# Channel mix of an RWKV layer: inputs from turned tokens with two affines in place of differences

## The chip, the cores and the metric

One Trainium2 chip, all 8 cores. Each core works on 4 of the 32 samples with the same program and its own data; nothing is exchanged. The metric is the device time of the slowest core in microseconds, as a median over runs.

## The reference, cut to what matters

A cross attention layer comes first, then an RWKV layer of 256 channels over 64 tokens a sample. The change is in the last part of the second layer, the channel mix:

```python
xc = _ln(x, ln2_w, ln2_b)                       # (x - mean) * rsqrt(var + eps) * w + b
sxc = concat([state[:, 0][:, None], xc[:, :-1]], axis=1) - xc    # token before, less token
xk2 = xc + sxc * fmaa_k
xr2 = xc + sxc * fmaa_r
rr = sigmoid(xr2 @ fWr.T)
kk = square(relu(xk2 @ fWk.T))
x = x + rr * (kk @ fWv.T)
```

The weights `ln2_w`, `ln2_b`, `fmaa_k`, `fmaa_r` are vectors over the 256 channels.

## The kernel before

A core's 4 samples of 64 tokens are 256 tokens, held as two pairs of samples (`PAIR_SAMPLES`, `PAIR_TOKENS`, TT = 2) of 128 tokens each. The 256 channels are two tiles of 128 (CT = 2). Each engine runs a program written out by hand; semaphores order them, and an engine handles its own instructions in the order written.

The stage around the change begins when the output product of the time mix is in PSUM (line 1448). VectorE adds it to `X` (`residual`, L1110), with tokens on the partitions, and takes mean and variance of each token (`moments`, L172 and L174). ScalarE makes 1/std by a logarithm and an exponential (`inverse_std`, L179 and L182). VectorE writes the normalised tokens `xh_channel` (`normalise`, L187). TensorE transposes them into PSUM, so that channels lie on the partitions (`turn`, L195; the banks are `turn2[pair][tile]`), and the affine with `ln2_w` and `ln2_b` writes `xa_channel`: on ScalarE in `affine` (L1255), and for tile 1 of the first pair on VectorE (L1122). `xa_channel` has 65 columns a sample: column 0 is the state, columns 1 to 64 are the tokens, so that columns 0 to 63 are the token before. VectorE takes the difference of both views for both tiles at once into `sx_channel` (`difference`, L1133) and forms `fk` and `fr` = `sx` * weight + `xa` with four instructions a pair (`mixes_of`, L982).

TensorE then runs `key` and `receptance` of the first pair, of the second pair, and three `value` products. Key waits for `fk` tile by tile, receptance for both tiles of `fr`, value for the squares of the keys. ScalarE takes relu of the keys (L1268) and tanh of the receptances (L1271), VectorE squares (L1150), gates and adds (L1156, L1162), and SyncE stores.

`keep_clock(nc, bank, n)` (L147) issues n products of 128x128 by 128x512 in bf16 on a buffer of zeros; nobody reads their result. Eight stand ahead of the first turn and seven between the two turns. The logarithm and the exponential need one table of ScalarE, tanh another; the load of tanh's table is L1265, behind the last affine.

Earlier, in the attention layer, GpSimd scales softmax rows (L400) and behind its ninth group copies the states (L410, L411) and halves the group norm's weights into `gn_half` (L415).

Of the kernel before, what the change touches and what calls it, by code (L numbers as in the profile page):

```python
# [15 lines left out]
ACT = mybir.ActivationFunctionType  # L16

CORES = 8
B_ALL, L, C = 32, 64, 256
B = B_ALL // CORES  # L20
P = 128
# [6 lines left out]
T = B * L  # L28
TT = T // P
CT = C // P  # L30
# [80 lines left out]
class Shared:  # L111


    def __init__(self, nc, es, sb, sem):
        self.psum = es.enter_context(nc.psum_tensor("psum", [P, 8 * 512], FP32))
        self.banks = [self.psum[:, b * 512:(b + 1) * 512] for b in range(8)]
        self.params = sb("params_sb", [P, WIDTH])
        self.X = sb("X", [P, PAIRS, C])
        self.ident = sb("ident", [P, P])
        self.eps = sb("eps", [P, 1])  # L120
        self.idle = sb("idle", [P, 512], BF16)
        self.shift = sb("shift_sb", [P, 2, CT, B])
        self.state = sb("state_sb", [P, CT, HS, B])
        self.norm1 = Norm(sb, sem, "time")
        self.norm2 = Norm(sb, sem, "channel")
        self.gn_half = sb("gn_half", [P, 2, CT])
        self.a = sb("a", [P, CT * HS, B, L])
        self.xx = sb("xx", [P, CT, T])
        self.state_sum = sb("state_sum", [P, CT, B])
        self.constants_ready = sem("constants_ready")  # L130
        self.state_centred = sem("state_centred")
        self.decay_zeroed = sem("decay_zeroed")
        self.low_input = sem("low_input")
        self.low_product = sem("low_product")
# [15 lines left out]
class Norm:  # L150


    def __init__(self, sb, sem, name):
# [13 lines left out]
        self.state_in = sem("state_in_" + name)  # L167
        self.diff_done = sem("diff_done_" + name)

    def moments(self, nc, dve, X, j):  # L170

        nc.vector.bn_stats(self.stat[:, j, :], X[:, j, :]).then_inc(self.stats_done, 1)  # L172
        dve.wait_ge(self.stats_done, j + 1)
        nc.vector.bn_aggr(self.mom[:, j, :], self.stat[:, j, :]).then_inc(self.moments_done, 1)  # L174

    def inverse_std(self, nc, act, eps, j):

# [25 lines left out]
    def affine(self, nc, act, banks, weight, bias, samples, done=0):  # L203

        for c in range(CT):
            act.wait_ge(self.turned, done + c + 1)
            nc.scalar.activation(self.xa[:, c, samples, 1:L + 1], by_sample(banks[c][:, 0:T])[:, samples, :],
                                 ACT.Identity, scale=weight[:, c:c + 1], bias=bias[:, c:c + 1])\
                .then_inc(self.affine_done, 1)
# [8 lines left out]
def by_sample(t):  # L218
    return t.rearrange("p (b l) -> p b l", l=L)
# [34 lines left out]
def attention(nc, sb, sem, shared, dram):  # L254
# [132 lines left out]
    def gpsimd(pool):  # L387
        pool.wait_ge(loaded0[2], 16)
        nc.gpsimd.tensor_copy(ident[:, :], par0("ident")).then_inc(ident_copied, 1)

        def normalise(g, h):

            s = g % 2
            pool.wait_ge(recip_ready, 2 * g + h + 1)
            for q in range(QT):
                n = 2 * h + q
                if g == UNITS - 1 and n == 2 * QT - 1:
                    break
                row = probs[:, g % PROBS, h, q, :]
                nc.gpsimd.tensor_scalar(row, row, recip[:, s, n:n + 1], 1.0, ALU.mult, ALU.mult)\  # L400
                    .then_inc(norm_ready, 1)

        for g in range(UNITS):
            for h in range(2):
                normalise(g, h)

            if g == UNITS // 2 + 1:

                pool.wait_ge(loaded_shift, 16)
                nc.gpsimd.tensor_copy(norm1.xa[:, :, :, 0], shared.shift[:, 1, :, :]).then_inc(norm1.state_in, 1)  # L410
                nc.gpsimd.tensor_copy(shared.norm2.xa[:, :, :, 0], shared.shift[:, 0, :, :])\  # L411
                    .then_inc(shared.norm2.state_in, 1)
                pool.wait_ge(loaded_params, 16)
                at = OFF["gn_w"][0]
                nc.gpsimd.tensor_scalar(shared.gn_half.rearrange("p a c -> p (a c)"),  # L415
                                        shared.params[:, at:at + 2 * CT], 0.5, 0.0, ALU.mult, ALU.add)\
                    .then_inc(shared.constants_ready, 1)

    def vector(dve):
        nc.vector.memset(shared.idle[:, :], 0.0).then_inc(idle_set, 1)  # L420
# [396 lines left out]
def rwkv(nc, sb, sem, shared, dram):  # L817
# [27 lines left out]
    rs = sb("rs", [P, RING, T])  # L845
    spread_copy = sb("spread_copy", [P, 2, T])
    fk, fr = (sb(n, [P, CT, T]) for n in ("fk", "fr"))
    kk = sb("kk", [P, TT, CT * P])
    rr = sb("rr", [P, TT, C])

# [3 lines left out]
             "v_product", "v_taken", "r_product", "r_taken", "ruk_ready", "ruk_summed",  # L854
             "own_ready", "gate_product", "gate_tanh", "gate_ready", "v_spread", "kv_by_dve", "kv_by_pool", "spread_copied", "state_ready",
             "rs_by_pool", "rs_by_dve", "rs_summed", "squared", "group_var", "group_log", "group_rstd",
             "scaled", "gated", "output_product", "residual_added", "affine_by_dve",
             "key_input", "receptance_input", "key_product",
             "key_relu", "key_squared", "receptance_product", "receptance_tanh", "value_product", "value_gated",
             "output_ready", "stored"]  # L860
# [73 lines left out]
    def tiles_by_sample(t):  # L934
        return t.rearrange("p c (b l) -> p c b l", b=B)
# [43 lines left out]
    def vector(dve):  # L979
        def mixed(dst, N, weight, c, done, samples):  # L980

            nc.vector.scalar_tensor_tensor(by_sample(dst[:, c, :])[:, samples, :],  # L982
                                           by_sample(N.sx[:, c, :])[:, samples, :],
                                           vec[weight][:, c:c + 1], N.xa[:, c, samples, 1:L + 1],
                                           ALU.mult, ALU.add).then_inc(done, 1)
# [122 lines left out]
        def residual(b):  # L1108
            dve.wait_ge(S["output_product"], b + 1)
            nc.vector.tensor_tensor(X[:, b, :], output_bank[b], X[:, b, :], ALU.add)\  # L1110
                .then_inc(S["residual_added"], 1)

        residual(0)
        dve.wait_ge(S["residual_added"], 1)
        N2.moments(nc, dve, X, 0)
        residual(1)
        N2.normalise(nc, dve, X, 0)
        dve.wait_ge(S["residual_added"], 2)
        N2.moments(nc, dve, X, 1)

        dve.wait_ge(N2.turned, 2)
        nc.vector.tensor_scalar(N2.xa[:, 1, PAIR_SAMPLES[0], 1:L + 1], by_sample(turn2[0][1][:, 0:P]),  # L1122
                                vec["ln2_w"][:, 1:2], vec["ln2_b"][:, 1:2], ALU.mult, ALU.add)\
            .then_inc(S["affine_by_dve"], 1)

        def difference(b):

            dve.wait_ge(N2.affine_done, 1 if b == 0 else 1 + CT)
            if b == 0:
                dve.wait_ge(S["affine_by_dve"], 1)  # L1130
                dve.wait_ge(N2.state_in, 1)
            samples = PAIR_SAMPLES[b]
            nc.vector.tensor_tensor(tiles_by_sample(N2.sx[:, :, :])[:, :, samples, :],  # L1133
                                    N2.xa[:, :, samples, 0:L], N2.xa[:, :, samples, 1:L + 1],
                                    ALU.subtract).then_inc(N2.diff_done, 1)

        def mixes_of(b):
            dve.wait_ge(N2.diff_done, b + 1)
            for dst, weight, done in ((fk, "fmaa_k", S["key_input"]), (fr, "fmaa_r", S["receptance_input"])):
                for c in range(CT):  # L1140
                    mixed(dst, N2, weight, c, done, PAIR_SAMPLES[b])

        difference(0)
        N2.normalise(nc, dve, X, 1)
        mixes_of(0)
        difference(1)
        mixes_of(1)
        for b in range(TT):
            dve.wait_ge(S["key_relu"], b + 1)
            nc.vector.tensor_tensor(kk[:, b, :], kk[:, b, :], kk[:, b, :], ALU.mult).then_inc(S["key_squared"], 1)  # L1150
# [20 lines left out]
    def scalar(act):  # L1171
# [80 lines left out]
        def affine(b, c):  # L1252

            act.wait_ge(N2.turned, CT * b + c + 1)
            nc.scalar.activation(N2.xa[:, c, PAIR_SAMPLES[b], 1:L + 1],  # L1255
                                 by_sample(turn2[b][c][:, b * P:(b + 1) * P]), ACT.Identity,
                                 scale=vec["ln2_w"][:, c:c + 1], bias=vec["ln2_b"][:, c:c + 1])\
                .then_inc(N2.affine_done, 1)

        N2.inverse_std(nc, act, shared.eps, 0)  # L1260
        affine(0, 0)
        N2.inverse_std(nc, act, shared.eps, 1)
        for c in range(CT):
            affine(1, c)
        act.preload_act_table(ACT.Tanh)  # L1265
        for b in range(TT):
            act.wait_ge(S["key_product"], b + 1)
            nc.scalar.activation(kk[:, b, :], key_bank[b], ACT.Relu).then_inc(S["key_relu"], 1)  # L1268
        for b in range(TT):
            act.wait_ge(S["receptance_product"], b + 1)  # L1270
            nc.scalar.activation(rr[:, b, :], receptance_bank[b], ACT.Tanh, scale=0.5)\  # L1271
                .then_inc(S["receptance_tanh"], 1)

    def tensor(pe):
# [174 lines left out]
                .then_inc(S["output_product"], 1)  # L1449
        shared.keep_clock(nc, banks[4], 8)  # L1450
        N2.turn(nc, pe, turn2[0], ident, [0])
        shared.keep_clock(nc, banks[4], 7)
        N2.turn(nc, pe, turn2[1], ident, [1])

        def key(b):
# [139 lines left out]
```

## Time and profile before

| | us |
|---|---|
| median of 3 runs | 117.31 |
| lowest, highest | 116.76, 119.81 |
| the profiled execution, its own time | 117.86 |
| span of its slowest core (core 6) | 116.1 |
| spans of the other seven cores | 113.7 to 114.5 |

The span runs from a core's first to its last instruction. Of core 6, TensorE is busy 103.1 us of 116.1 (89%), VectorE 86.7 (75%), ScalarE 69.3 (60%), GpSimd 46.3 (40%). The stage that the change touches lies between 101.6 and 112.3 us; on core 0 its instructions stand within 0.03 us of where they stand on core 6. All times below are from the start of core 6's span.

### The profile page before, as it was taken

The page shows a single profiled execution, that of the slowest core. Times are in us where ns is not written, and L with a number is a line of the kernel's source. Part 1 is how long each engine was busy: PE and PEld are TensorE (multiplying, and loading weights), DVE is VectorE, ACT ScalarE, POOL GpSimd, SP SyncE. Part 2 cuts the span into 40 slices and gives each one's busy share as a digit, 9 for nine tenths or more (in the row PEclk, how much of TensorE's full clock was granted, in tenths as well). Part 3 has the DMA queues.
Part 4 walks back from the last instruction along what each step waited for, and adds up shares of the span by engine and source line. Part 5 has one row for each costly group of instructions (what it writes and reads, how often), then busy time and mean ns, then how long its engine had stood idle before and what let it go on. Part 6 is the DMA issues. An engine that isn't in the chain of part 4 may idle for free.

```text
span 116.1 us, 2642 instructions; the slowest of 8 cores (113.7 to 116.1 us)
## 1 busy us (share of the span) xinstructions
PE 103.1 (89%) x931; PEld 67.1 (58%) x934; DVE 86.7 (75%) x214; ACT 69.3 (60%) x214; POOL 46.3 (40%) x94
## 2 busy tenths in 40 slices
PE   5989988999999999999859997899898897899930
PEld 2356665666756665666547645668565472557830
DVE  0346884967987788997694798984999999688650
ACT  4034797989878987999788826143430218526700
POOL 0001066484526667486665000043799972000000
PEclk9999999999999999999999999999999999999997
DMA  2991999940000000000000000000000000000011
GB/s 48 197 215 43 161 272 325 310 159 0 3 6 0 0 0 3 6 0 0 3 6 0 6 0 0 0 0 3 0 0 6 0 0 0 0 0 0 0 50 46
DMA packets 1981, 5.42 MB, mean 47 GB/s; under 512 B 432, under 2 KB 1584, under 8 KB 1840
## 3 DMA queue, kind: packets, MB, share of 16 engines
q1 hardware_dynamic: 1680, 4.91, 15.4%
q10 hardware_dynamic: 288, 0.33, 1.9%
q8 instruction: 8, 0.13, 0.5%
q14 instruction: 5, 0.04, 0.1%
HBM read 4.98 MB, written 0.26 MB: 45 GB/s over the span
## 4 chain that ended last, share of the span: by engine, by line
PE 67%; DVE 10%; POOL 8%; ACT 5%; issue 5%; DVEq 0%; POOLq 0%; ACTq 0%
PE psum L713 13%; PE psum L757 12%; PE psum L147 9%; PE psum L737 8%; POOL rs L976 6%; PE psum L693 3%; PE psum L683 3%; ACT probs L588 3%; PE psum L249 2%; POOL a L955 2%; PE psum L1461 2%; PE psum L1277 2%; DVE s L1074 2%; PE psum L1376 2%; PE psum L1468 1%
## 5 line engine op out<-in xcount | busy, mean ns | idle before, releaser
L400 POOL TENSOR_SCALAR probs<-probs,recip 128x256 f32<-128x256 f32 x63 | 29.2, 482 | 22.7 <-DVE recip L462 22.6
L588 ACT ACTIVATE probs<-psum,neg_max 128x256 f32<-128x256 f32 x64 | 29.7, 479 | 0.0
L456 DVE TENSOR_REDUCE neg_max<-psum 128x4 f32<-128x1024 f32 x16 | 19.5, 1218 | 2.4 <-PE psum L713 2.4
L713 PE MATMUL psum<-cd,qq 64*128 64x256 f32 x128 | 17.9, 395 | 0.6 <-ACT probs L588 0.6
L757 PE MATMUL psum<-pT,z 128*64 128x256 f32 x128 | 17.2, 391 | 1.3 <-DVE pT L486 1.2
L757 PEld LDWEIGHTS psum<-pT,z 128*64 128x64 f32 x128 | 8.2, 136 | 9.3 <-issue 5.0
L588 ACT ACTIVATION_READ_ACCUMULATOR probs<-psum,neg_max 128x1 f32 x64 | 13.5, 210 | 0.0
L737 PEld LDWEIGHTS psum<-ident,probs 64*128 64x128 f32 x256 | 9.5, 138 | 6.6 <-issue 6.1
L713 PEld LDWEIGHTS psum<-cd,qq 64*128 64x128 f32 x128 | 12.0, 186 | 1.7 <-issue 0.7
L976 POOL TENSOR_TENSOR rs<-r,s 128x256 f32<-128x256 f32 x15 | 10.9, 735 | 4.5 <-ACT r L1193 2.8
L147 PE MATMUL psum<-idle 128*128 128x512 bf16 x37 | 11.3, 447 | 1.6 <-DVE idle L420 1.2
L486 DVE COPY pT<-psum 128x512 f32<-128x512 f32 x16 | 10.9, 682 | 2.1 <-PE psum L737 1.9
L737 PE MATMUL psum<-ident,probs 64*128 64x64 f32 x256 | 11.5, 228 | 0.8 <-DVE xa_time L473 0.5
L613 ACT COPY pT<-psum 128x512 f32<-128x512 f32 x16 | 9.4, 588 | 4.2 <-PE psum L737 4.1
L1074 DVE TENSOR_TENSOR_SCAN s<-psum,a 128x256 f32<-128x256 f32 x16 | 10.7, 685 | 0.4
L1376 PE MATMUL psum<-v,params_sb 128*128 128x256 f32 x32 | 9.6, 395 | 1.3 <-DVE a L1065 1.3
L1376 PEld LDWEIGHTS psum<-v,params_sb 128*128 128x128 f32 x32 | 5.6, 189 | 3.9 <-DVE a L1065 3.0
L147 PEld LDWEIGHTS psum<-idle 128*128 128x128 bf16 x40 | 4.1, 113 | 5.8 <-issue 2.2
L948 POOL TENSOR_TENSOR xj<-xj,xa_time 128x256 f32<-128x256 f32 x2 | 1.3, 680 | 13.4 <-DVE xj L1003 13.4
L469 DVE TENSOR_SCALAR qq<-psum,qq_bias 128x256 f32<-128x256 f32 x8 | 3.7, 480 | 4.0 <-PE psum L683 4.0
L1065 DVE TENSOR_TENSOR a<-psum,k 128x252 f32<-128x252 f32 x12 | 4.9, 409 | 1.9 <-PE psum L1376 1.6
L1277 PE MATMUL psum<-xj,params_sb 128*128 128x256 f32 x24 | 6.3, 383 | 0.0
(142 smaller groups left out, 149.7 us busy)
## 6 DMA issues: line engine op xcount, KB each, us to landing
params_sb<-params_dram SPq DMA_DIRECT2D x1, 3408.0 KB, 14.8
cd<-ctx_dram SPq DMA_DIRECT2D x2, 256.0 KB, 7.2
params_sb<-params_dram SPq DMA_DIRECT2D x1, 322.5 KB, 7.5
params_sb<-params_dram ACTq DMA_DIRECT2D x1, 260.0 KB, 5.9
X<-x_dram SPq DMA_DIRECT2D x1, 256.0 KB, 3.6
out_dram<-X SPq DMA_DIRECT2D x2, 128.0 KB, 2.9
params_sb<-params_dram ACTq DMA_DIRECT2D x1, 65.0 KB, 3.5
state_sb<-state_dram SPq DMA_DIRECT2D x1, 32.0 KB, 2.9
```

Of the source, the lines that this page charges most:

```text
L147: nc.tensor.matmul(bank[:, :], self.idle[:, 0:P], self.idle[:, :], start=True, stop=True)
L400: nc.gpsimd.tensor_scalar(row, row, recip[:, s, n:n + 1], 1.0, ALU.mult, ALU.mult)\
L456: nc.vector.tensor_reduce(neg_max[:, g % 2, :], both_scores(g), mybir.AxisListType.X, ALU.max, negate=True)\
L486: nc.vector.tensor_copy(row_half(g, 1), blocks(turned[1])).then_inc(pT_by_dve, 1)
L588: nc.scalar.activation(probs[:, g % PROBS, h, q, :], scores(g, h)[:, q * C:(q + 1) * C], ACT.Exp, bias=neg_max[:, s, n:n + 1], accum_out=s ...
L613: nc.scalar.copy(row_half(g, 0), blocks(turned[0])).then_inc(pT_by_act, 1)
L713: ins = nc.tensor.matmul(scores(g, h)[:, q * C:(q + 1) * C], qq[HALF[h], m, v, q * P:(q + 1) * P], cd[HALF[h], m, :], start=True, stop=True)
L737: ins = nc.tensor.transpose(blocks(turned[r])[:, (h * QT + k) * QT + q, :], probs[rows, g % PROBS, h, q, k * P:(k + 1) * P], ident[rows, r ...
L757: ins = nc.tensor.matmul(acc[m % 2][HALF[h]], z[:, m, k, 2 * v + h, :], pT[:, g % 2, h, k, :], start=v == 0 and k == 0, stop=v == HP - 1 a ...
L976: nc.gpsimd.tensor_tensor(rs[:, n % RING, :], r[:, c, :], s[:, n % RING, :], ALU.mult)\
L1074: nc.vector.tensor_tensor_scan(s[:, n % RING, :], factors.rearrange("p b l -> p (b l)"), a[:, n, :, :].rearrange("p b l -> p (b l)"), 0.0, ...
L1376: nc.tensor.matmul(spread_bank(n), spread[:, t, :], v1[:, c, :], start=True, stop=True)\
```

## The change

The token before is scaled as it was, but the token itself comes straight from PSUM with an affine of its own. With m a weight, xa + (before - xa) * m = before * m + xa * (1 - m), and xa * (1 - m) = xh * (ln2_w * (1 - m)) + ln2_b * (1 - m). So:

- GpSimd computes `keep` = 1 - m for both weights and both tiles, and `kept_affine` = `ln2_w` * keep and `ln2_b` * keep, with one and four small instructions behind `gn_half`.
- `difference` and `mixes_of` go. `keep_token(b, m, c)` on VectorE writes `kept` = xh * scale + bias, 128 columns from PSUM, for pair b, weight m (0 key, 1 receptance) and tile c; `mix_in(b, m, c)` makes `fk` or `fr` = before * m + `kept`, with one instruction of 128 columns. Seven of the eight `kept` pieces are VectorE's, one (pair 0, key, tile 1) is ScalarE's.
- `moments` is split. The second pair's bn_stats stands ahead of the first normalise, its bn_aggr right behind it; ScalarE's logarithm and exponential of the second pair stand ahead of the first affine.
- The second normalise stands ahead of the first keep and mix.
- The two affines of the second pair on ScalarE are apart, the second one waiting for VectorE's fourth keep.
- The table load for tanh stands behind the first relu.
- Three idle products in place of seven lie between the two turns.

```diff
@@ gpsimd, behind gn_half
+                at = OFF["fmaa_k"][0]
+                nc.gpsimd.tensor_scalar(shared.keep.rearrange("p m c -> p (m c)"),
+                                        shared.params[:, at:at + 2 * CT], -1.0, 1.0, ALU.mult, ALU.add)\
+                    .then_inc(shared.keep_ready, 1)
+                pool.wait_ge(shared.keep_ready, 1)
+                for m in range(2):
+                    for part, name in enumerate(("ln2_w", "ln2_b")):
+                        nc.gpsimd.tensor_tensor(shared.kept_affine[:, m, part, :], shared.keep[:, m, :],
+                                                shared.par(name), ALU.mult).then_inc(shared.keep_ready, 1)
@@ vector
+        def keep_token(b, m, c):
+            tokens = PAIR_TOKENS[b]
+            nc.vector.tensor_scalar(kept[:, m, c, tokens], turn2[b][c][:, tokens],
+                                    shared.kept_affine[:, m, 0, c:c + 1], shared.kept_affine[:, m, 1, c:c + 1],
+                                    ALU.mult, ALU.add).then_inc(S["kept_by_dve"], 1)
+
+        def mix_in(b, m, c):
+            dst, weight, done = ((fk, "fmaa_k", S["key_input"]), (fr, "fmaa_r", S["receptance_input"]))[m]
+            samples, tokens = PAIR_SAMPLES[b], PAIR_TOKENS[b]
+            nc.vector.scalar_tensor_tensor(by_sample(dst[:, c, tokens]), N2.xa[:, c, samples, 0:L],
+                                           vec[weight][:, c:c + 1], by_sample(kept[:, m, c, tokens]),
+                                           ALU.mult, ALU.add).then_inc(done, 1)
+
         residual(0)
         dve.wait_ge(S["residual_added"], 1)
         N2.moments(nc, dve, X, 0)
         residual(1)
+        dve.wait_ge(S["residual_added"], 2)
+        N2.statistics(nc, X, 1)
         N2.normalise(nc, dve, X, 0)
-        dve.wait_ge(S["residual_added"], 2)
-        N2.moments(nc, dve, X, 1)
-
-        dve.wait_ge(N2.turned, 2)
+        N2.aggregate(nc, dve, 1)
+
+        dve.wait_ge(shared.keep_ready, 5)
+        dve.wait_ge(N2.state_in, 1)
+        dve.wait_ge(N2.turned, CT)
         nc.vector.tensor_scalar(N2.xa[:, 1, PAIR_SAMPLES[0], 1:L + 1], by_sample(turn2[0][1][:, 0:P]),
                                 vec["ln2_w"][:, 1:2], vec["ln2_b"][:, 1:2], ALU.mult, ALU.add)\
             .then_inc(S["affine_by_dve"], 1)
...
-        difference(0)
         N2.normalise(nc, dve, X, 1)
-        mixes_of(0)
-        difference(1)
-        mixes_of(1)
+        dve.wait_ge(N2.affine_done, 1)
+        keep_token(0, 0, 0)
+        dve.wait_ge(S["kept_by_dve"], 1)
+        mix_in(0, 0, 0)
+        dve.wait_ge(S["affine_by_dve"], 1)
+        dve.wait_ge(S["kept_by_act"], 1)
+        mix_in(0, 0, 1)
+        for c in range(CT):
+            keep_token(0, 1, c)
+        for c in range(CT):
+            dve.wait_ge(S["kept_by_dve"], 2 + c)
+            mix_in(0, 1, c)
+
+        dve.wait_ge(N2.turned, 2 * CT)
+        keep_token(1, 0, 1)
+        dve.wait_ge(N2.affine_done, 2)
+        keep_token(1, 0, 0)
+        dve.wait_ge(S["kept_by_dve"], 5)
+        mix_in(1, 0, 0)
+        dve.wait_ge(N2.affine_done, 3)
+        mix_in(1, 0, 1)
+        for c in range(CT):
+            keep_token(1, 1, c)
+        for c in range(CT):
+            dve.wait_ge(S["kept_by_dve"], 6 + c)
+            mix_in(1, 1, c)
@@ scalar
-        N2.inverse_std(nc, act, shared.eps, 0)
+        for b in range(TT):
+            N2.inverse_std(nc, act, shared.eps, b)
         affine(0, 0)
-        N2.inverse_std(nc, act, shared.eps, 1)
-        for c in range(CT):
-            affine(1, c)
-        act.preload_act_table(ACT.Tanh)
+        act.wait_ge(S["affine_by_dve"], 1)
+        act.wait_ge(shared.keep_ready, 5)
+        nc.scalar.activation(kept[:, 0, 1, 0:P], turn2[0][1][:, 0:P], ACT.Identity,
+                             scale=shared.kept_affine[:, 0, 0, 1:2], bias=shared.kept_affine[:, 0, 1, 1:2])\
+            .then_inc(S["kept_by_act"], 1)
+        affine(1, 0)
+        act.wait_ge(S["kept_by_dve"], 4)
+        affine(1, 1)
         for b in range(TT):
             act.wait_ge(S["key_product"], b + 1)
             nc.scalar.activation(kk[:, b, :], key_bank[b], ACT.Relu).then_inc(S["key_relu"], 1)
+            if b == 0:
+                act.preload_act_table(ACT.Tanh)
@@ tensor
         N2.turn(nc, pe, turn2[0], ident, [0])
-        shared.keep_clock(nc, banks[4], 7)
+        shared.keep_clock(nc, banks[4], 3)
         N2.turn(nc, pe, turn2[1], ident, [1])
```

## Rows read from the trace of the kernel before

**Rows 1.** First line of the page, and the list of cores: span, granted clock.
```profile
span 116.1 us, 2642 instructions; the slowest of 8 cores (113.7 to 116.1 us)
...
core 6: 116.1 us, clock 0.995
```

**Rows 2.** Chain that ended last, core 6, from 105.9 us: start, length, what.
```profile
105.98 1.02 PE psum L1461 x8
107.00 0.87 PE psum L1468 x4
107.86 0.95 PE psum L1461 x8
108.81 0.87 PE psum L1468 x4
109.68 0.88 PE psum L1475 x4
```

**Rows 3.** Timeline of TensorE, core 6: start, length, engine, line, what, count, idle before.
```profile
103.75 0.43 PE L195 MATMUL psum<-ident,xh_channel 128*128 128x128 f32 x2
104.03 1.67 PE L147 MATMUL psum<-idle 128*128 128x512 bf16 x7
105.54 0.44 PE L195 MATMUL psum<-ident,xh_channel 128*128 128x128 f32 x2
105.81 1.18 PE L1461 MATMUL psum<-fk,params_sb 128*128 128x128 f32 x8
...
108.65 1.03 PE L1468 MATMUL psum<-params_sb,fr 128*128 128x256 f32 x4
109.51 1.92 PE L1475 MATMUL psum<-params_sb,kk 128*128 128x256 f32 x12
```

**Rows 4.** Timeline of VectorE, core 6, 102.6 to 108.4 us.
```profile
102.60 0.39 DVE L1110 TENSOR_TENSOR X<-psum,X 128x256 f32<-128x256 f32 x1
103.28 0.41 DVE L187 TENSOR_SCALAR xh_channel<-X,mom_channel,rstd_channel 128x256 f32<-128x256 f32 x1 [0.29 <-ACT rstd_channel L182]
103.61 0.42 DVE L172 BATCH_NORM_STATS2 stat_channel<-X 128x6 f32<-128x256 f32 x1
...
104.23 0.41 DVE L1122 TENSOR_SCALAR xa_channel<-psum,params_sb 128x128 f32<-128x128 f32 x1
104.73 0.43 DVE L1133 TENSOR_TENSOR sx_channel<-xa_channel 128x256 f32<-128x256 f32 x1
105.07 0.41 DVE L187 TENSOR_SCALAR xh_channel<-X,mom_channel,rstd_channel 128x256 f32<-128x256 f32 x1
105.39 0.61 DVE L982 SCALAR_TENSOR_TENSOR fk<-sx_channel,params_sb,xa_channel 128x128 f32<-128x128 f32 x2
105.92 0.61 DVE L982 SCALAR_TENSOR_TENSOR fr<-sx_channel,params_sb,xa_channel 128x128 f32<-128x128 f32 x2
106.74 0.43 DVE L1133 TENSOR_TENSOR sx_channel<-xa_channel 128x256 f32<-128x256 f32 x1 [0.21 <-ACT xa_channel L1255]
...
107.73 0.61 DVE L982 SCALAR_TENSOR_TENSOR fr<-sx_channel,params_sb,xa_channel 128x128 f32<-128x128 f32 x2
```

**Rows 5.** Timeline of ScalarE, core 6, 104.1 to 108.1 us.
```profile
104.12 0.46 ACT L1255 ACTIVATE xa_channel<-psum,params_sb 128x128 f32<-128x128 f32 x1 [0.87 <-PE psum L195]
104.47 0.28 ACT L179 ACTIVATE rstd_channel<-mom_channel,eps 128x1 f32<-128x1 f32 x1
104.79 0.20 ACT L182 ACTIVATE rstd_channel<-rstd_channel 128x1 f32<-128x1 f32 x1
...
106.73 1.28 ACT L1265 ACT_TABLE_LOAD   x1
108.02 0.38 ACT L1268 ACTIVATE kk<-psum 128x256 f32<-128x256 f32 x1
```

**Rows 6.** Groups of VectorE's instructions by form: busy us, mean ns, idle before.
```profile
L982 DVE SCALAR_TENSOR_TENSOR fk<-sx_channel,params_sb,xa_channel 128x128 f32<-128x128 f32 x4 | 1.2, 348 | 0.0
...
L187 DVE TENSOR_SCALAR xh_channel<-X,mom_channel,rstd_channel 128x256 f32<-128x256 f32 x2 | 0.8, 412 | 0.3 <-ACT rstd_channel L182 0.3
...
L1122 DVE TENSOR_SCALAR xa_channel<-psum,params_sb 128x128 f32<-128x128 f32 x1 | 0.4, 413 | 0.0
```

**Rows 7.** Timeline of GpSimd, core 6, 46 to 48.2 us.
```profile
46.04 0.20 POOL L415 TENSOR_SCALAR gn_half<-params_sb 128x4 f32<-128x4 f32 x1
47.95 0.48 POOL L400 TENSOR_SCALAR probs<-probs,recip 128x256 f32<-128x256 f32 x1 [1.72 <-DVE recip L462]
```

**Rows 8.** Busy time by stretch: TensorE, loads, VectorE, ScalarE, GpSimd; clock, DMA.
```profile
16.00:20.00 4.00, 3.06 (x34) 1.99 (x32) 2.24 (x6) 3.22 (x14) 2.58 (x6) 1.00 0.98 311
...
104.00:108.00 4.00, 4.00 (x26) 2.81 (x25) 3.63 (x14) 2.92 (x6) 0.00 (x0) 1.00 0.00 0
```

More of the change, by code:

```diff
@@ L126, in __init__ @@
         self.gn_half = sb("gn_half", [P, 2, CT])
+        self.keep = sb("keep", [P, 2, CT])
+        self.kept_affine = sb("kept_affine", [P, 2, 2, CT])
+        self.keep_ready = sem("keep_ready")
         self.a = sb("a", [P, CT * HS, B, L])
@@ L168, in __init__, with statistics, aggregate, moments @@
         self.diff_done = sem("diff_done_" + name)
-    def moments(self, nc, dve, X, j):
+    def statistics(self, nc, X, j):
         nc.vector.bn_stats(self.stat[:, j, :], X[:, j, :]).then_inc(self.stats_done, 1)
+    def aggregate(self, nc, dve, j):
         dve.wait_ge(self.stats_done, j + 1)
         nc.vector.bn_aggr(self.mom[:, j, :], self.stat[:, j, :]).then_inc(self.moments_done, 1)
+    def moments(self, nc, dve, X, j):
+        self.statistics(nc, X, j)
+        self.aggregate(nc, dve, j)
     def inverse_std(self, nc, act, eps, j):
@@ L847, in rwkv @@
     fk, fr = (sb(n, [P, CT, T]) for n in ("fk", "fr"))
+    kept = sb("kept", [P, 2, CT, T])
     kk = sb("kk", [P, TT, CT * P])
@@ L856, in rwkv @@
              "rs_by_pool", "rs_by_dve", "rs_summed", "squared", "group_var", "group_log", "group_rstd",
-             "scaled", "gated", "output_product", "residual_added", "affine_by_dve",
+             "scaled", "gated", "output_product", "residual_added", "affine_by_dve", "kept_by_act", "kept_by_dve",
              "key_input", "receptance_input", "key_product",
@@ L1124, in vector @@
             .then_inc(S["affine_by_dve"], 1)
[L1126 to L1139, printed above, removed]
-                for c in range(CT):
-                    mixed(dst, N2, weight, c, done, PAIR_SAMPLES[b])
-        difference(0)
-        N2.normalise(nc, dve, X, 1)
-        mixes_of(0)
-        difference(1)
-        mixes_of(1)
+        N2.normalise(nc, dve, X, 1)
+        dve.wait_ge(N2.affine_done, 1)
[23 more added lines that the diff above has]
+            mix_in(1, 1, c)
         for b in range(TT):
@@ L1258, in affine @@
                 .then_inc(N2.affine_done, 1)
-        N2.inverse_std(nc, act, shared.eps, 0)
+        for b in range(TT):
+            N2.inverse_std(nc, act, shared.eps, b)
         affine(0, 0)
-        N2.inverse_std(nc, act, shared.eps, 1)
-        for c in range(CT):
-            affine(1, c)
-        act.preload_act_table(ACT.Tanh)
+        act.wait_ge(S["affine_by_dve"], 1)
[6 more added lines that the diff above has]
+        affine(1, 1)
         for b in range(TT):
```

## The prediction

> **What bounds the kernel now.** The page's first line and the list of cores come first: the profiled core spans 116.1 us, and that execution took 117.86 us, so 1.76 us lie outside the span [rows 1]. It is 0.55 us above the median of the runs shown, 117.31 us. The chain that ended last, read from 105 us on, is then almost only TensorE: key products of the first pair of samples 1.02 us, receptance 0.87, the same for the second pair, and the first value product 0.88 [rows 2]. The reader should see that no other engine stands between these pieces. The timeline of each engine tells how close the others are. TensorE begins the second turn (the transposes) at 105.54, the first key product at 105.81, the second receptance at 108.65 [rows 3]. VectorE is nearly as full: from 104.73 to 108.34 it runs without a pause, but for 0.2 us ahead of 106.74 [rows 4]. Its last receptance input is done at 108.34 (107.73 + 0.61), and TensorE takes it at 108.65: a slack of 0.3 us. Its first key input is done at 105.39 + 0.35 = 105.74, and the key product starts 0.07 us later: no slack. So in this stage TensorE is the bound, with VectorE 0.3 us behind it, and any microsecond put on VectorE beyond that comes out at the end.
>
> **The cost of one step.** On VectorE three forms count [rows 6]. A tensor_scalar of 128 columns from PSUM with two per-partition operands takes 413 ns; the change's new `keep_token` has exactly this form. A mix (scalar_tensor_tensor, 128 columns) takes 348 ns. A normalise, 256 columns from SBUF, takes 412 ns. An instruction that depends on nothing recent starts before its forerunner ends: 104.73 to 105.07 for one of 0.43, 105.07 to 105.39 for one of 0.41, two mixes of 0.35 in 0.61 together [rows 4]. So the pace is the duration less 0.08 to 0.09: 0.33 us for a keep, 0.26 for a mix, 0.34 for a difference (`sx`), 0.32 for a normalise. A dependent one starts 0.04 after the end.
>
> For the keep's 0.33 I take the bounds 0.26 (as cheap as a mix) and 0.41 (no overlap, since waits stand between). I stay at 0.33, since the 413 ns row has its very form. The normalise row shows 256 columns in the time of 128. That may tempt one to expect the keeps at the quick pace too. The Trainium skill (VectorE: DVE Perf Modes, "Why PSUM operands drop a tier") says that the two-port mode needs its source in SBUF and that an fp32 source in PSUM runs at single pace. The rows agree, 412 ns for 256 columns against 413 for 128 [rows 6]; at double pace seven keeps would be 0.07 us cheaper each, and the sum below would be 0.6 us in place of 1.1.
>
> **Statistics moved up.** VectorE waits 0.29 us ahead of the first normalise at 103.28 [rows 4]. The second pair's bn_stats (0.42) goes in there, but it needs the second residual, 102.60 + 0.39, and so runs 103.03 to 103.46. The first normalise slips from 103.28 to 103.37: +0.09, and with it the first turn, 103.75 to 103.84 [rows 3]. The aggregate runs at 103.69 to 103.87. The logarithm (0.28) and the exponential (0.20), which stood at 104.47 and 104.79 behind the first affine [rows 5], run at 103.91 and 104.23. The affine of ScalarE (0.46) moves behind them, from 104.12 to about 104.34, and ends at 104.80. VectorE's affine goes 104.23 to 104.32, and the second normalise follows it at 104.65 in place of 105.07. So the second turn can start at 105.12 in place of 105.54: 0.42 us gained for TensorE, if anything can use it.
>
> **Idle products.** Seven at 0.216 us filled 104.03 to 105.54 [rows 3]. Three end at 104.77, so that they no longer hold up the turn at 105.12. Seven would have ended at 105.63. This edit only lets the 0.42 through; taken alone it is worth nothing, since the seven ended just as the operand of the turn came.
>
> **The mixes, first pair.** Gone: one difference (0.34) and its place ahead of the normalise. New on VectorE: three keeps. With the paces above: keep of tile 0 at 104.97 (to 105.38), its mix 105.42 to 105.77, mix of tile 1 to 106.03 (its kept part comes from ScalarE at 104.77 to 105.23, in an idle stretch, at no cost). So the key inputs are ready at 105.77 and 106.03: the gain of 0.42 is used up by the keep, and the key product starts at 105.82, as before. Then keeps at 105.95 and 106.28, mixes at 106.61 and 106.87, the last done at 107.22; before it was 105.92 + 0.61 = 106.53 [rows 4]. The key products end at 106.84, so TensorE now waits until 107.27 for the receptance, which ran from 106.83. Loss: 0.44 us.
>
> **The mixes, second pair.** Four keeps in place of one difference. Keep of tile 1 at 107.14, of tile 0 at 107.47 (to 107.88), mix of tile 0 done at 108.27; the affine of tile 1 waits on ScalarE for the keep of tile 1 (107.55), ends at 108.05 and just precedes its mix, 108.18 to 108.53. Keeps at 108.45 and 108.78, mixes at 109.10 and 109.37, the last done at 109.71 against 108.34 before. Behind these wait both squares of the keys: at 109.64 and 110.07, early enough. TensorE: receptance to 108.14, key product at 108.32 to about 109.36, receptance at 109.76 in place of 108.65 [rows 3]. From there on nothing changes: receptance 0.87, value 0.88 [rows 2], the gating. The end moves by 109.76 - 108.65 = **+1.1 us**.
>
> The same by counting: VectorE gets 7 keeps x 0.33 = 2.3 us and loses 2 differences x 0.34 = 0.7; that is +1.6. It wins back the 0.21 pause ahead of 106.74, and the 0.3 us of slack to TensorE: +1.1. With keeps at 0.26 it is 7 x 0.07 less, +0.6; at 0.41 it is 7 x 0.08 more, +1.7.
>
> **The table load** stands behind the first relu now. Before it ran 106.73 to 108.01 with the relu held until 108.02 [rows 5]. That relu was off the path: the first value product started at 109.51 only. Now the relu starts at about 107.96, behind the affine of tile 1, the load runs 108.36 to 109.64, the second relu goes at once, and its square ends at 110.49, ahead of the second value product at 111.5. Worth nothing; what hides it is the late receptance. Bounds: 0 to +0.3 (rival 3).
>
> **GpSimd.** Five small instructions and a wait come behind `gn_half` at 46.04 (0.20 each), about 0.8 us, in a pause that lasts until 47.95, which VectorE's reciprocals end [rows 7]. Nothing; without this cover at most 0.8 us.
>
> **Sum.** 117.86 + 1.1 = 118.96 us against the profiled execution, 117.31 + 1.1 = **118.4 us** against the median, 0.9% slower. A change of under 2% (2.3 us) is about what a measurement of this kernel can't tell from none, so this is a "within 2%".
>
> **Rivals.**
> 1. The turn sets the end, not VectorE: faster. If the added keeps cost little, the second turn's 0.42 us goes through to the end: 117.31 - 0.4 = 116.9 us. For it: TensorE is the chain from 105.5 on. Against it: the 413 ns row. The point of decision: the last receptance input must be done by 108.60 for no loss, 1.1 us before the time above, thus keeps of 0.33 - 1.1/7 = 0.17 us; for the whole gain 0.33 - 1.5/7 = 0.11. Chance 0.10.
> 2. Hidden: VectorE's added work goes half into waits that I don't see, or keeps run at 0.20 to 0.26: 0 to +0.6, about 117.6 us. For it: the overlaps are known to 0.05 us only, over eighteen instructions. Chance 0.13.
> 3. The load holds ScalarE for longer than its row. If the engine were held for another load's length after it, 2 x 1.28 from 108.36, the second relu would start at 110.92, its square end at 111.8, and the second value product begin 0.3 us later: +1.4, 118.7 us. Against it: the relu begins 0.01 us after the load [rows 5]. Chance 0.03. The Trainium skill (ScalarE: Activation LUTs, "What ACT_TABLE_LOAD costs") counts a drain of some 1.38 us on top of the 1283 ns, which would give about this; the trace doesn't show it here.
> 4. The clock falls. With fewer idle products and the new waits, TensorE is busy for some 2.8 us of 104 to 108 in place of 4.00, less than the 3.06 of 16 to 20, where the granted clock stayed at 1.00 [rows 8]. If it fell to 1.2 from 2.4 GHz at 108, the 3.8 us of products left would take up to 3.8 us more: 122.2 us. Chance 0.03.
> 5. The forecast: +0.6 to +1.7, 117.9 to 119.0 us. Chance 0.71.
>
> **Range and chances.** Forecast and rival 2 and 3 together hold 0.87. Run to run differences of the median of three (116.76 to 119.81) widen it; I take 117.2 to 119.4. Faster by over 2%: only a gain with a lucky median, 0.01. Slower by over 2%: rival 4 and the keeps at their dear end with an unlucky median, 0.05. The rest is 0.94.
>
> **What the changed profile would show.** Right: second turn near 105.1; first key product near 105.8; pauses of TensorE ahead of both receptances of about 0.4 us each, ended by VectorE; VectorE without pause from 104.3 to 110; keeps of 0.41 us; the last receptance input near 109.7. Wrong: keeps under 0.3 us; the first key product before 105.6; a granted clock under 1 before 111 us; a pause on ScalarE behind the load; GpSimd's next normalise after 48 us.

## The result and the profile after

The changed kernel takes 118.55 us (median of 4 runs, 118.39 to 118.67); beside it the kernel before took 117.2 us. The ratio is 1.0136 (95% interval 1.0093 to 1.0179): slower by 1.4%, forecast were 0.9% and a time of 118.4 us. Timed once more (e10 below) the ratio was 1.0145 (1.0066 to 1.0224). Every ratio here leaves out executions in which a core was disturbed; they lie up to 5 us higher, with either kernel.

The span of a core moves by some tenths from one execution to the next, because its inputs arrive at other times. So the table below measures the stage alone, from the start of the first residual addition to the start of the first gating of a value, both on VectorE. Over the eight cores it was 8.98 to 9.01 us before and 10.22 to 10.23 after. Below it is given to 0.01 us; a core's own start cancels.

| start in the stage, us | before | forecast | after |
|---|---|---|---|
| first turn | 2.17 | 2.26 | 2.24 |
| second turn | 3.96 | 3.54 | 3.61 |
| first key product | 4.23 | 4.24 | 4.31 |
| first receptance | 5.25 | 5.69 | 5.74 |
| second key product | 6.12 | 6.74 | 6.76 |
| second receptance | 7.07 | 8.18 | 8.19 |
| first value product | 7.93 | 9.05 | 9.16 |
| first gating | 9.00 | 10.12 | 10.22 |

The forecast column is the prediction's times less 101.58, the stage's start on the core that it read; its last two lines are 0.87 and another 1.07 us (9.00 - 7.93) behind the second receptance. All rows of after are from core 3, whose stage starts at 102.02. First its line in the list of cores (span, granted clock):

```profile
core 3: 116.1 us, clock 0.997
```

The chain that ended last of the same core, with start and length, answers to [rows 2]; `DVEq L1157` is VectorE's sequencer at the wait for the first turn:

```profile
104.74 0.05 DVEq L1157
104.79 0.05 issue
104.84 0.41 DVE xa_channel L1158
...
106.54 0.64 DVE kept L1135 x2
107.18 0.52 DVE fr L1142 x2
107.70 0.65 DVE kept L1135 x2
108.35 0.03 issue
108.38 0.61 DVE fk L1142 x2
108.99 0.64 DVE kept L1135 x2
109.63 0.53 DVE fr L1142 x2
110.17 0.04 issue
110.21 1.13 PE psum L1515 x4
111.34 0.88 PE psum L1522 x4
```

Where TensorE stood alone before, VectorE's keeps and mixes stand until 110.17. The timeline of TensorE shows the other side, its waits (in brackets: the pause ahead and what ended it); it answers to [rows 3]:

```profile
104.26 0.44 PE L204 MATMUL psum<-ident,xh_channel 128*128 128x128 f32 x2
104.54 0.81 PE L150 MATMUL psum<-idle 128*128 128x512 bf16 x3
105.63 0.44 PE L204 MATMUL psum<-ident,xh_channel 128*128 128x128 f32 x2 [0.28 <-DVE xh_channel L196]
106.33 1.20 PE L1508 MATMUL psum<-fk,params_sb 128*128 128x128 f32 x8 [0.27 <-DVE fk L1142]
107.76 1.13 PE L1515 MATMUL psum<-params_sb,fr 128*128 128x256 f32 x4 [0.23 <-DVE fr L1142]
108.78 1.20 PE L1508 MATMUL psum<-fk,params_sb 128*128 128x128 f32 x8
110.21 1.13 PE L1515 MATMUL psum<-params_sb,fr 128*128 128x256 f32 x4 [0.23 <-DVE fr L1142]
111.18 1.92 PE L1522 MATMUL psum<-params_sb,kk 128*128 128x256 f32 x12
```

The pause in brackets is counted from the modelled end of a product. Products really cease earlier: the second turn's two need 0.28 us [rows 3] and so leave TensorE at 105.91, 0.42 before the key product. Ahead of the first receptance it is 107.76 - (106.33 + 1.02) = 0.41, with the length of the key products in [rows 2].

The timeline of VectorE answers to [rows 4], the group of its keeps (busy us, mean ns) to [rows 6]:

```profile
103.47 0.43 DVE L174 BATCH_NORM_STATS2 stat_channel<-X 128x6 f32<-128x256 f32 x1
103.81 0.40 DVE L196 TENSOR_SCALAR xh_channel<-X,mom_channel,rstd_channel 128x256 f32<-128x256 f32 x1
...
104.84 0.41 DVE L1158 TENSOR_SCALAR xa_channel<-psum,params_sb 128x128 f32<-128x128 f32 x1 [0.54 <-PE psum L204]
105.17 0.40 DVE L196 TENSOR_SCALAR xh_channel<-X,mom_channel,rstd_channel 128x256 f32<-128x256 f32 x1
105.49 0.41 DVE L1135 TENSOR_SCALAR kept<-psum,kept_affine 128x128 f32<-128x128 f32 x1
105.93 0.61 DVE L1142 SCALAR_TENSOR_TENSOR fk<-xa_channel,params_sb,kept 128x128 f32<-128x128 f32 x2
106.46 0.72 DVE L1135 TENSOR_SCALAR kept<-psum,kept_affine 128x128 f32<-128x128 f32 x2
107.10 0.61 DVE L1142 SCALAR_TENSOR_TENSOR fr<-xa_channel,params_sb,kept 128x128 f32<-128x128 f32 x2
...
109.55 0.60 DVE L1142 SCALAR_TENSOR_TENSOR fr<-xa_channel,params_sb,kept 128x128 f32<-128x128 f32 x2
```
```profile
L1135 DVE TENSOR_SCALAR kept<-psum,kept_affine 128x128 f32<-128x128 f32 x7 | 2.6, 404 | 0.0
```

From 104.84 to 110.15 VectorE has no pause of more than 0.04 us. Two keeps take 0.72 us, so the pace is 0.72 - 0.40 = 0.32.

GpSimd's new instructions, on the same core, answer to [rows 7]:

```profile
46.62 0.19 POOL L428 TENSOR_SCALAR keep<-params_sb 128x4 f32<-128x4 f32 x1
46.90 0.64 POOL L434 TENSOR_TENSOR kept_affine<-keep,params_sb 128x2 f32<-128x2 f32 x4
48.40 0.48 POOL L409 TENSOR_SCALAR probs<-probs,recip 128x256 f32<-128x256 f32 x1 [0.86 <-DVE recip L480]
```

They end at 47.54, 0.86 us ahead of the next scaling, which VectorE's reciprocals release, as before. This core's whole program lies 0.43 us later than that of [rows 7], the copy of the states too (46.19 against 45.76), so the scaling at 48.40 is not late.

### The profile page after: what moved, and what is told of

Its sections match the earlier page's. It is cut to its first block, busy times and chain, and to the rows that moved or that the text cites. A ratio compares the mean times of both kernels' runs of the same rounds, so it can differ in the third digit from the quotient of the medians.

```text
span 115.9 us, 2651 instructions; the slowest of 8 cores (115.0 to 116.1 us)
## 1 busy us (share of the span) xinstructions
PE 103.8 (90%) x930; PEld 67.0 (58%) x930; DVE 87.5 (76%) x219; ACT 70.1 (60%) x215; POOL 47.1 (41%) x99
## 4 chain that ended last, share of the span: by engine, by line
PE 64%; DVE 14%; POOL 8%; issue 6%; ACT 5%; DVEq 0%; POOLq 0%; ACTq 0%
PE psum L731 13%; PE psum L775 12%; PE psum L150 8%; PE psum L755 8%; POOL rs L995 5%; PE psum L711 3%; ACT probs L606 3%; PE psum L701 3%; PE psum L258 2%; DVE kept L1135 2%; PE psum L1324 2%; DVE s L1093 2%; PE psum L1423 2%; PE psum L1339 1%; PE psum L1367 1%
```

## The experiments

Twelve runs followed; e9 is e8 once more and e10 the changed kernel. The stage is that of the table; where the cores differ by more than 0.03 us, it says so.

| | stage, us |
|---|---|
| before | 9.00 |
| changed | 10.22 |
| e1 keeps read SBUF | 9.78 |
| e2 no keeps for the receptance | 9.10 |
| e3 new mixes alone | 10.53 |
| e4 statistics alone | 8.95 |
| e5 receptance keeps on ScalarE | 9.15 |
| e6 seven idle products | 10.22 |
| e7 balanced | 9.00 |
| e8, e9 hybrid | 8.86 |
| e11 table load back | 10.22 |
| e12 no idle products | 10.36 to 11.77 |

**e1, the price of a keep.**

```diff
-            nc.vector.tensor_scalar(kept[:, m, c, tokens], turn2[b][c][:, tokens],
+            nc.vector.tensor_scalar(kept[:, m, c, tokens], N2.xh[:, b, c * P:(c + 1) * P],
```

> The changed kernel, with VectorE's seven keeps reading the normalised tokens in SBUF (128 columns, not transposed) in place of the turned ones in PSUM; the values of fk and fr are therefore other ones. The stage is measured from the first residual addition to the first gating of a value: 9.00 us before the change, 10.22 us after it. Theory (VectorE's added keeps set the end, at 0.33 us each from PSUM): a keep takes 0.34 in place of 0.41 us, its pace is 0.26, seven save 0.46 to 0.49 us, stage 9.75 us. Rival (the keeps' pace is waits and fixed cost, not columns): keeps stay near 0.41, stage 10.2. Rival (TensorE's own waits set the end): keeps shorter, stage 10.2.

The group of the keeps on core 0:

```profile
L1135 DVE TENSOR_SCALAR kept<-xh_channel,kept_affine 128x128 f32<-128x128 f32 x7 | 2.1, 340 | 0.0
```

340 ns in place of 404, and a stage of 9.78 us: 0.44 less, where seven times 0.064 make 0.45. What VectorE saves comes out at the end in full, so VectorE sets the end and not TensorE. It also shows what the source in PSUM costs: 0.064 of a keep's 0.404 us. The prediction weighed a rule of the Trainium skill (VectorE: DVE Perf Modes, "Why PSUM operands drop a tier"): an fp32 source in PSUM runs at single pace. The run agrees: 340 ns from SBUF, 404 from PSUM. Whether the 64 ns grow with the columns, as by that rule, or are a fixed price, no run separates.

**e2, fewer keeps.** `mix_in` reads `kept[:, 0, c, tokens]` for both weights, and the calls for the receptance go:

```diff
-        for c in range(CT):
-            keep_token(0, 1, c)
...
-        for c in range(CT):
-            keep_token(1, 1, c)
```

> The changed kernel without VectorE's four keeps for the receptance; fr is formed from the key's kept part, so its values are other ones. Theory: VectorE has 4 x 0.33 = 1.3 us less, its last mix is done ahead of TensorE, which becomes the bound again: both receptances start without a pause, stage 9.15 us (9.00 and the 0.08 by which the first key product starts later than before, and some 0.1 for waits). Rival (the end is set by the new waits between ScalarE and VectorE for the banks of the second pair): stage 9.8 us or more, with pauses of VectorE of 0.3 us and more.

9.08 to 9.10 us. TensorE on core 0, whose stage starts at 101.68:

```profile
106.00 1.20 PE L1502 MATMUL psum<-fk,params_sb 128*128 128x128 f32 x8 [0.27 <-DVE fk L1142]
107.03 1.03 PE L1509 MATMUL psum<-params_sb,fr 128*128 128x256 f32 x4
107.89 1.11 PE L1502 MATMUL psum<-fk,params_sb 128*128 128x128 f32 x8
108.85 1.03 PE L1509 MATMUL psum<-params_sb,fr 128*128 128x256 f32 x4
```

Both receptances start without a pause. Of the 1.22 us that the change costs, the four receptance keeps carry 1.12. The other 0.1 is the later first key product (4.32 against 4.23).

**e3 and e4, the halves of the change.** e3 is the changed kernel with this taken back, and seven idle products:

```diff
-        dve.wait_ge(S["residual_added"], 2)
-        N2.statistics(nc, X, 1)
         N2.normalise(nc, dve, X, 0)
-        N2.aggregate(nc, dve, 1)
+        dve.wait_ge(S["residual_added"], 2)
+        N2.moments(nc, dve, X, 1)
...
-        for b in range(TT):
-            N2.inverse_std(nc, act, shared.eps, b)
+        N2.inverse_std(nc, act, shared.eps, 0)
         affine(0, 0)
+        N2.inverse_std(nc, act, shared.eps, 1)
```

e4 is the kernel before with the opposite edit, three idle products, and

```diff
+        N2.normalise(nc, dve, X, 1)
         difference(0)
-        N2.normalise(nc, dve, X, 1)
         mixes_of(0)
```

> The new mixes alone: the second pair's statistics, logarithm and exponential are where they were before the change, and seven idle products stand between the turns. Theory: the second normalise goes back by 0.34 us, and as VectorE sets the end, all its keeps and mixes with it: stage 10.22 + 0.33 = 10.55 us. Rival (the moved statistics are worth nothing in the changed kernel, as the turn is hidden): 10.2 us.

> The kernel before with only the other half of the change: the second pair's statistics, logarithm and exponential up, the second normalise ahead of the first difference, three idle products. The differences stay. Theory: the second turn comes 0.4 us sooner, but the first key product waits for fk, which comes 0.03 to 0.08 us later, and TensorE runs full from there: stage 9.05 us. Rival (the second turn sets the end of the kernel before): stage 8.6 us.

e3: 10.53 us, the second normalise is later and everything on VectorE with it. So the moved statistics are worth 0.31 us, but only in a kernel that VectorE limits. e4: 8.95 us, 0.10 under its expectation and 0.05 under the kernel before; the second turn starts at 3.50 in place of 3.96, so nearly all of that gain is lost. Its rows on core 0 (stage from 101.47):

```profile
104.97 0.44 PE L201 MATMUL psum<-ident,xh_channel 128*128 128x128 f32 x2 [0.18 <-DVE xh_channel L193]
105.70 1.20 PE L1468 MATMUL psum<-fk,params_sb 128*128 128x128 f32 x8 [0.28 <-DVE fk L988]
```

The first key product is at 4.23, where it was before: it waits for `fk`, not for the turn. So an earlier turn alone does not reach the end, and rival 1 of the prediction would need an earlier `fk` as well. In e1, with keeps of 340 ns, the first key product is at 4.25, still no sooner than before. What keeps of 0.17 us and less would do, the price that the rival asks for, no run shows. What e4 does gain is 0.05 us: the second key products start at 6.13, as before, but the second tile of `fk` is now done 0.19 us ahead of them (before: 0.12 behind their start), and the second receptance starts at 7.02 in place of 7.07.

**e5, the keeps on the other engine.** The receptance's four keeps become ScalarE's, in this form:

```diff
+        nc.scalar.activation(kept[:, 1, 0, PAIR_TOKENS[0]], turn2[0][0][:, PAIR_TOKENS[0]], ACT.Identity,
+                             scale=shared.kept_affine[:, 1, 0, 0:1], bias=shared.kept_affine[:, 1, 1, 0:1])\
+            .then_inc(S["kept_by_act"], 1)
```

> The changed kernel with the four receptance keeps moved from VectorE to ScalarE, which pauses there for 1.6 us; three keeps stay on VectorE. Theory (VectorE's count of keeps sets the end): VectorE has 4 x 0.33 = 1.3 us less, TensorE is the bound again, stage 9.1 to 9.2 us, as with the keeps left out; total about 1.0 us under the changed kernel, equal to the kernel before within 0.2 us. Rival (the keeps cost as much wherever they stand, since ScalarE's relus wait behind them): stage 9.6 us or more.

9.14 to 9.15 us; the whole at 0.995 of the kernel before (0.985 to 1.006). The keeps are the same as in the changed kernel; only their engine differs, and with it the waits. ScalarE had a pause of 1.61 us there, ahead of its last affine (changed kernel, core 3):

```profile
108.06 0.46 ACT L1295 ACTIVATE xa_channel<-psum,params_sb 128x128 f32<-128x128 f32 x1 [1.61 <-DVE kept L1135]
```

**e6 and e12, idle products.** e6 has `keep_clock(nc, banks[4], 7)` between the turns again; e12 has neither this call nor the one ahead of the first turn.

> The changed kernel with seven idle products between the turns again. Theory: the second turn waits for them, 0.1 us later than the operand would allow before the change and some 0.5 us later than now, but the key product starts 0.1 us later at most and VectorE sets the end: stage 10.2 us. Rival (the fewer idle products carry a gain): stage 10.4 us or more. Rival (they held the clock up): the stage is shorter than 10.2 us.

> The changed kernel with no idle product at all in this stage, neither the eight ahead of the first turn nor the three between. TensorE then has 0.55 us of work in 3.7 us. Theory (idle products carry no work; the clock holds over a stage this short): stage 10.2 us, granted clock 1.00. Rival (they hold the clock up): the granted clock falls within the stage, products take up to double, stage 11 us or more.

e6: 10.22 us, the second turn at 4.03 (0.42 later) and the first key product where it was. The edit from seven to three carries nothing. e12 went against the theory. Busy time by stretch on core 7, whose stage starts at 101.48 (columns as in [rows 8]), and its products:

```profile
102.00:104.00 2.00, 0.37 (x3) 0.20 (x2) 1.69 (x6) 0.71 (x3) 0.00 (x0) 1.00 0.00 0
104.00:106.00 2.00, 1.05 (x5) 0.50 (x4) 1.67 (x6) 1.50 (x5) 0.00 (x0) 0.68 0.00 0
106.00:108.00 2.00, 2.00 (x9) 2.00 (x10) 1.96 (x7) 0.54 (x3) 0.00 (x0) 0.50 0.00 0
108.00:110.00 2.00, 2.00 (x7) 1.65 (x6) 1.95 (x7) 1.57 (x2) 0.00 (x0) 0.50 0.00 0
110.00:112.00 2.00, 2.00 (x10) 1.86 (x10) 0.27 (x1) 0.66 (x2) 0.00 (x0) 0.61 0.00 0
```
```profile
105.79 2.08 PE L1506 MATMUL psum<-fk,params_sb 128*128 128x128 f32 x8
107.66 1.91 PE L1513 MATMUL psum<-params_sb,fr 128*128 128x256 f32 x4
```

The granted clock falls to 0.50 (1.2 in place of 2.4 GHz) behind a stretch in which TensorE did 0.37 us of 2.00, and returns only near 111.5. Eight key products take 2.08 us for 1.20. Every core fell; they differ in when the clock fell and came back, and with that the stage: 10.36 us on the best, 11.77 on the worst. On cores 1, 3 and 6 it fell near 103 already, ahead of the first turn, and there the second turn came 0.25 us late as well.

**e11, the table load.**

```diff
         affine(1, 1)
+        act.preload_act_table(ACT.Tanh)
...
-            if b == 0:
-                act.preload_act_table(ACT.Tanh)
```

> The changed kernel with the table load back behind the last affine, ahead of the first relu. Theory (the load is covered wherever it stands): the first relu goes to 7.75 us of the stage, its square ends at 8.6, the value product starts at 9.16 as now: stage 10.22 us, and a relu 0.02 us behind the load. Rival (the load holds ScalarE longer than its 1.28 us): stage 10.3 us or more.

10.22 us, no difference. ScalarE on core 0:

```profile
107.52 1.28 ACT L1311 ACT_TABLE_LOAD   x1
108.81 0.66 ACT L1314 ACTIVATE kk<-psum 128x256 f32<-128x256 f32 x2
```

The relu starts 0.01 us behind the load, as in [rows 5]. The Trainium skill (ScalarE: Activation LUTs, "What ACT_TABLE_LOAD costs") adds a drain of some 1.38 us; no row of this kernel shows it behind the load. In the changed kernel too the second relu starts at 110.10 (core 3), 0.01 us behind a load that ends at 110.09. So rival 3 falls.

**e7, e8 and e9, a faster form.** Both begin the first pair with VectorE on tile 0 and ScalarE on tile 1, so that each works on a PSUM bank of its own. ScalarE also does both receptance keeps; that of tile 0 reads VectorE's bank once VectorE is done with it:

```diff
+        dve.wait_ge(N2.turned, 1)
+        nc.vector.tensor_scalar(N2.xa[:, 0, PAIR_SAMPLES[0], 1:L + 1], by_sample(turn2[0][0][:, 0:P]),
+                                vec["ln2_w"][:, 0:1], vec["ln2_b"][:, 0:1], ALU.mult, ALU.add)\
+            .then_inc(S["affine_by_dve"], 1)
+        keep_token(0, 0, 0)
         N2.normalise(nc, dve, X, 1)
```

For the second pair e7 has two keeps on VectorE and two on ScalarE. e8 takes the difference and the four mixes of the kernel before; e9 is e8 again.

> The new mixes spread over both engines: for the first pair VectorE does affine and key keep of tile 0 ahead of the second normalise, ScalarE does affine and key keep of tile 1 and both receptance keeps; for the second pair VectorE does the two key keeps, ScalarE both affines and both receptance keeps. VectorE has 3 keeps and 1 affine. Theory: first key input 0.1 to 0.15 us sooner than in the kernel before, TensorE full from there: stage 8.85 to 8.95 us, 0.1 us under the kernel before. Rival (handing banks and pieces between the engines costs more than it saves): 9.1 us or more.

> As the balanced version for the first pair, but the second pair uses the difference and four mixes of the kernel before. Theory: the second pair is not urgent, since TensorE is busy until 5.9 us of the stage; stage 8.8 to 8.9 us. Rival (the difference needs both affines and comes too late): a pause of TensorE ahead of the second key product, 9.0 us or more.

> The hybrid version once more, timed in five rounds on one chip beside the kernel before and the changed kernel. From its stage (8.86 us against 9.00 before and 10.22 changed): 0.14 us faster than the kernel before (ratio 0.999, not to be told from 1) and 1.36 us faster than the changed kernel (ratio 0.988). Rival (the stage says nothing of the total, the rest moves too): a ratio to the kernel before outside 0.995 to 1.003.

> The changed kernel itself in five rounds. By its stage it is 1.22 us slower than before: ratio 1.0104. The first measurement gave 1.0136. Rival (some 0.4 us more lie outside the stage): 1.013 or more.

e7 missed: 9.00 us, not 8.85 to 8.95. Its first key product is at 4.09, 0.14 sooner than before. But VectorE's two keeps of the second pair start at 4.80 and `fk` only at 5.62 (e8, with a difference: 5.49). Its product starts at 6.03, having waited for `fk`, and takes 1.04 us until the receptance (e8: 5.98 and 0.95). So what was won is lost. e8 and e9 gave 8.86 us on every core. Their first key product is at 4.10 too, and the second at 5.98, TensorE full between; rows of core 2 of e9 (stage from 102.09):

```profile
105.91 0.44 PE L204 MATMUL psum<-ident,xh_channel 128*128 128x128 f32 x2 [0.49 <-DVE xh_channel L196]
106.19 1.18 PE L1507 MATMUL psum<-fk,params_sb 128*128 128x128 f32 x8
107.20 1.03 PE L1514 MATMUL psum<-params_sb,fr 128*128 128x256 f32 x4
108.07 1.11 PE L1507 MATMUL psum<-fk,params_sb 128*128 128x128 f32 x8
109.02 1.03 PE L1514 MATMUL psum<-params_sb,fr 128*128 128x256 f32 x4
```

So the hybrid's stage is 0.14 us shorter than the kernel before and 1.36 shorter than the changed one. Of the 0.14, 0.05 is what the moved statistics give with no keep at all (e4). On the chip of e9 and e10 its median total was 117.06 us against 118.49 of the changed kernel, 1.4 less. From the kernel before it can't be told in the total: ratio 1.002 (0.997 to 1.007). e10 came out at 1.0145 (1.0066 to 1.0224), above the 1.0104 of its stage, which its interval includes. The median span over all cores and executions of that chip was 114.3 us before, 115.6 changed, 114.1 hybrid: +1.3 and -0.2, near the stage's +1.22 and -0.14.

## Why the prediction was right, and where it was off

**What bounds, and the mechanism: right.** VectorE with 0.3 us of slack behind TensorE took on 1.6 us of work and became the bound. e1 and e2 show it from two sides, a cheaper keep and fewer keeps, each within 0.05 us of its expectation.

**The size, 1.1 us: three terms of the stage were off, each by 0.1 us or less.** The stage grew by 1.22 us.
- *VectorE's affine.* It was put 0.48 us behind the turn, as before (104.23 against 103.75); it came 0.58 behind it (104.84 against 104.26). The chain shows VectorE's sequencer there at its last wait (L1157) and then 0.05 us of issue. The changed kernel has three waits ahead of this instruction instead of one. Two runs tell that these make the 0.1 us: e3 differs from the kernel before, up to this point, in the waits alone, and the affine comes 0.57 behind the turn (104.86 against 104.29, core 0); e4 has the moved statistics but one wait, and there it is 0.48 (104.19 against 103.71). The second turn and the first key product came 0.07 late by it.
- *The keep's pace* was 0.32 and not 0.33. By the second receptance this had won back the 0.07: 8.19 against 8.18.
- *The last receptance.* It was put at 0.87 us until the value product; it took 111.18 - 110.21 = 0.97, and 1.13 stand in its row where [rows 3] have 1.03. The rows of its weight loads (PEld) show why, the first of the kernel before on core 6, the second of the changed one on core 3:

```profile
108.54 0.73 PEld L1468 LDWEIGHTS psum<-params_sb,fr 128*128 128x128 f32 x4
110.21 0.73 PEld L1515 LDWEIGHTS psum<-params_sb,fr 128*128 128x128 f32 x4 [0.42 <-DVE fr L1142]
```

Before, the loads began 0.11 us ahead of the product at 108.65, under the key products. In the changed kernel they begin with it, since they wait too: their weights are `fr` itself. In e2, where nothing waits, the row is 1.03 again. The same shows where the weights had long been there: the second key product waits for `fk`, its weights are the parameters, and it takes 1.20 us in the changed kernel and 1.11 in e2. This step was left out of the prediction: a product that begins to wait costs its first weight load too.

**Statistics moved up: right.** The first turn came 0.07 us later (0.09 forecast), the second 0.35 sooner (0.42 forecast), and VectorE used the gain up.

**The agreement of the two sums was luck.** The prediction adds up +1.1 us a second time, by counting keeps against differences, pauses and slack. That count leaves out what the moved statistics give back, which the walk through the timeline has in it. e3 shows both: the new mixes alone cost 10.53 - 9.00 = 1.53 us, and the moved statistics return 0.31. The count had 1.1 for the mixes.

**Idle products, table load, GpSimd at nothing: right,** by e6, by e11, and by the pause that remained ahead of 48.40.

**Rival 1** did not come, as keeps cost 0.32 and not 0.17 us. It also named only half of its condition: e4 shows that without keeps the earlier turn gives 0.05 us, since `fk` releases the first key product. The first mix would have had to move too, as in the hybrid, and there 0.14 us was all. **Rival 4** did not happen in the changed kernel (clock 0.997 to 1.000), yet e12 shows that its mechanism is close by.

**The total of 118.4 us was closer than its parts.** The ratio of 1.0136 stands for 118.55 / 1.0136 = 116.96 us before, 0.35 under the 117.31 that the forecast added to. On 116.96 it would have been 118.1. The prediction also took the time outside the span, 1.76 us in its profiled execution, as unchanged. Total less longest span, over all executions, was 1.98 to 2.87 us in the changed kernel (ten, median 2.53) and 1.74 to 2.24 in the kernel before (25, timed beside the experiments, median 1.82). These 0.7 us more are enough for the 0.4 by which the change in the total, 1.6 us, exceeds that of the stage, 1.22.

**Left open.** What lengthens the time outside the spans. It is not the longer stage as such: e3, e6 and e11, with stages of 10.22 us and more, have 1.81, 1.85 and 1.89 us there in the one execution of each. The hybrid has 1.76 to 2.97 (sixteen, median 1.86). Both intervals of the changed kernel's ratio hold the stage's 1.22 us by itself.

## What to carry to other kernels

Before an algebraic rewrite that removes a dependency, count what it puts on each engine against that engine's slack in the same stage: here one 256-column difference became three or four 128-column steps from PSUM, at 0.32 us each, with 0.3 us to spare. Splitting the new steps between VectorE and ScalarE, which both read PSUM here, and keeping the old form for the second pair, turned +1.22 us into -0.14. To judge tenths of a microsecond in a program on eight cores, measure a stage between two fixed instructions on every core: this agreed to 0.03 us where totals left 0.5 us and more open. Look also at the total less the longest span, which a stage can't show.

## What was not expected of the hardware

Idle products that nobody reads are part of the timing. With eleven of them gone, TensorE did 0.37 us of work in the 2.00 us from 102 to 104 (core 7), the granted clock then fell to 0.50, on all eight cores by 106, and the stage lengthened by 0.14 to 1.55 us. With three between the turns in place of seven nothing happened. And a product that TensorE had to wait for took some 0.1 us longer than the same product without a wait (receptance 1.13 against 1.03, key 1.20 against 1.11), as its first weight load waited with it.
